# A two-layer graph convolution: the rank of an edge by a minimum over a marked row, not by a product with a one-hot and a sum

### What is the reference?

```python
def gcn_conv(x, W, b, row, col, num_nodes):      # 25,000 nodes, 250,000 edges
    h = x @ W
    ...                                          # self loops are appended to row and col
    deg = segment_sum(ones, col_sl)
    dinv = rsqrt(maximum(deg, 1.0))
    norm = dinv[row_sl] * dinv[col_sl]
    msg = h[row_sl] * norm[:, None]
    return segment_sum(msg, col_sl) + b

h1 = gcn_conv(emb, W1, b1, row, col, NTOKEN)
lookup = gcn_conv(h1, W2, b2, row, col, NTOKEN)
return lookup[r_input]                           # 102,400 rows of 64
```

### What does the change do?

The diagonal of the triangle that counts earlier partitions is -65536, so that after the first pair of matmuls the one rank of a row that belongs to the edge's own block is lower than all others by a mark. VectorE reads that minimum straight from PSUM; a mask on the column takes the mark off. The other triangle has +65536 on its diagonal and takes the mark back out of the table, and a third matrix, the identity, adds the edge itself. The product `picked` and its instruction are gone; the matmuls after the read are four for a batch where they were two, and stand later in TensorE's order.

```diff
-        before = sb("before", [P, P], F16)
-        not_before = sb("not_before", [P, P], F16)
+        before = sb("before", [P, P], BF16)
+        after = sb("after", [P, P], BF16)
+        itself = sb("itself", [P, P], BF16)
...
-        blk_onehot = sb("blk_onehot", [P, W8, NB], F16)
-        picked = sb("picked", [P, W8, NB], F32)
+        blk_onehot = sb("blk_onehot", [P, W8, NB], BF16)
...
+            for triangle, mark in ((before, -MARK), (after, MARK)):
+                pool.affine_select(out=triangle[:, :], in_=triangle[:, :], compare_op=ALU.not_equal, fill=float(mark),
+                                   base=0, pattern=[[1, P]], channel_multiplier=-1).then_inc(triangles_made, 1)
...
             def rank_rest(s):
 
                 pe.wait_ge(rank_step, s * RANK + 1)
-                for h in range(2):
-                    last = add(rank_ps[:, h, :], not_before[0:EP, :], halves[0:EP, h, :])
+                for counted_by in (after, itself):
+                    for h in range(2):
+                        last = add(rank_ps[:, h, :], counted_by[0:EP, :], halves[0:EP, h, :])
                 last.then_inc(rank_advanced, 1)
...
             def both(s, g, odd, more=True):
...
                     multiply_visit(0, g, k, odd)
                     place_column(s, k)
-                    if more and k == 0:
+                    if more and k == 2:
                         rank_rest(s + 1)
...
-            def pick_ranks(s):
+            def least_ranks(s):
+
                 dve.wait_ge(rank_summed, s + 1)
-                dve.tensor_tensor(picked[E, :, :].rearrange("p (h j) n -> p h (j n)", h=2), rank_ps[E, :, :],
-                                  blk_onehot[E, :, :].rearrange("p (h j) n -> p h (j n)", h=2), ALU.mult).then_inc(rank_step, 1)
-
-            def sum_ranks(s):
-                dve.wait_ge(rank_step, s * RANK + 1)
-                with nc.allow_low_precision(reason="one whole number among zeros"):
-                    dve.tensor_reduce(place_i[E, 0, :], picked[E, :, :], AX.X,
-                                      ALU.add).then_inc(rank_step, 1)
+                with nc.allow_low_precision(reason="a whole number"):
+                    dve.tensor_reduce(place_i[E, 0, :].rearrange("p (h j) -> p h j", h=2),
+                                      rank_ps[E, :, :].rearrange("p h (j n) -> p h j n", n=NB), AX.X,
+                                      ALU.min).then_inc(rank_step, 1)
...
-                dve.tensor_scalar(tcol[E, b, :], place_i[E, 0, :], 7, None, ALU.logical_shift_right).then_inc(rank_step, 1)
+                dve.tensor_scalar(tcol[E, b, :], place_i[E, 0, :], 7, RW - 1, ALU.logical_shift_right,
+                                  ALU.bitwise_and).then_inc(rank_step, 1)
...
-BOTH = [("blocks",), ("target", 0), ("column", 0), ("late add", 4), ("target", 1), ("pick",), ("late add", 5), ("column", 1),
-        ("target", 2), ("sum",), ("late add", 6), ("column", 2), ("cut",), ("late add", 7), ("column", 3), ("load",),
+BOTH = [("blocks",), ("target", 0), ("column", 0), ("late add", 4), ("target", 1), ("late add", 5), ("column", 1),
+        ("target", 2), ("least",), ("late add", 6), ("column", 2), ("cut",), ("late add", 7), ("column", 3), ("load",),
```

More of the change, by code:

```diff
@@ L75 @@
 NOWHERE = 600.0
+MARK = 1 << 16
 assert NT % ET == 0 and CV <= RW and CB * W8 * CHUNKS == EC and CB + TURN < VB and GROUPS % 2 and (VB - GROUPS) % 2 == 0 and CHUNKS * VB % 2 and NB == HIGH and BN == LOW
@@ L81 @@
 assert 3 * EC <= HISTW + CHUNKS * SLOTS <= RINGT * FEAT - SLOTS and RINGT <= P and CHUNKS * GB * P < 1 << 15
+assert CV * P < MARK and MARK // P % RW == 0
 assert CB % 2 == 0 and GROUPS == CB - 1 and LOOPED * STEPS + 4 == CB - 2
@@ L182, in build @@
         by_group = distance[0:HIGH, :].bitcast(F32)
-        sign_half = picked[0:HIGH, :, :].rearrange("p j n -> p (j n)")[:, 0:LOW + 1]
+        sign_half = sb("sign_half", [HIGH, LOW + 1], F32)[:, :]
         summed = dec[0][0:HIGH, 0:2 * CHUNKS * W8].rearrange("p (a c j) -> p a c j", a=2, c=CHUNKS)
@@ L287, in build @@
         GATHERS = CHUNKS * GB
-        RANK = 6
+        RANK = 5
         DEC = 9
@@ L365, in _ @@
                                base=0, pattern=[[1, P]], channel_multiplier=-1).then_inc(triangles_made, 1)
-            pool.affine_select(out=not_before[:, :], in_=ones[:, :], compare_op=ALU.is_ge, fill=0.0,
+            pool.affine_select(out=after[:, :], in_=ones[:, :], compare_op=ALU.is_gt, fill=0.0,
                                base=0, pattern=[[-1, P]], channel_multiplier=1).then_inc(triangles_made, 1)
+            pool.affine_select(out=itself[:, :], in_=ones[:, :], compare_op=ALU.is_equal, fill=0.0,
+                               base=0, pattern=[[1, P]], channel_multiplier=-1).then_inc(triangles_made, 1)
+            pool.wait_ge(triangles_made, 3)
+            for triangle, mark in ((before, -MARK), (after, MARK)):
+                pool.affine_select(out=triangle[:, :], in_=triangle[:, :], compare_op=ALU.not_equal, fill=float(mark),
+                                   base=0, pattern=[[1, P]], channel_multiplier=-1).then_inc(triangles_made, 1)
             for r in range(2):
@@ L572, in _ @@
             pe.wait_ge(w12_copied, 2)
-            pe.wait_ge(triangles_made, 2)
+            pe.wait_ge(triangles_made, 5)
             pe.matmul(onehot_ps, zeros[:, 0:HIGH], ramp[:, 0:HROW], start=True, stop=False, skip_group_check=True)
@@ L702, in sort_batch @@
                 place_column(s, 0)
+                place_column(s, 1)
                 rank_rest(s + 1)
-                place_column(s, 1)
                 pe.wait_ge(emb_loaded[b], i * 16 + 16)
@@ L719, in place_batch @@
                     place_column(s, j)
-                    if j == 0:
+                    if j == 1:
                         rank_rest(s + 1)
@@ L984, in block_onehots, with cut_places, cast_places @@
                            edge_hi[E, bass.ds(s * (2 * W8), 2 * W8)].rearrange("p (j r) -> p j r", r=2)).then_inc(blk_onehots, 1)
-            def pick_ranks(s):
+            def least_ranks(s):
                 dve.wait_ge(rank_summed, s + 1)
-                dve.tensor_tensor(picked[E, :, :].rearrange("p (h j) n -> p h (j n)", h=2), rank_ps[E, :, :],
-                                  blk_onehot[E, :, :].rearrange("p (h j) n -> p h (j n)", h=2), ALU.mult).then_inc(rank_step, 1)
-            def sum_ranks(s):
+                with nc.allow_low_precision(reason="a whole number"):
+                    dve.tensor_reduce(place_i[E, 0, :].rearrange("p (h j) -> p h j", h=2),
+                                      rank_ps[E, :, :].rearrange("p h (j n) -> p h j n", n=NB), AX.X,
+                                      ALU.min).then_inc(rank_step, 1)
+            def cut_places(s, b):
                 dve.wait_ge(rank_step, s * RANK + 1)
-                with nc.allow_low_precision(reason="one whole number among zeros"):
-                    dve.tensor_reduce(place_i[E, 0, :], picked[E, :, :], AX.X,
-                                      ALU.add).then_inc(rank_step, 1)
-            def cut_places(s, b):
+                dve.tensor_scalar(place_i[E, 1, :], place_i[E, 0, :], P - 1, None, ALU.bitwise_and).then_inc(rank_step, 1)
+                dve.tensor_scalar(tcol[E, b, :], place_i[E, 0, :], 7, RW - 1, ALU.logical_shift_right,
+                                  ALU.bitwise_and).then_inc(rank_step, 1)
+            def cast_places(s):
                 dve.wait_ge(rank_step, s * RANK + 2)
-                dve.tensor_scalar(place_i[E, 1, :], place_i[E, 0, :], P - 1, None, ALU.bitwise_and).then_inc(rank_step, 1)
-                dve.tensor_scalar(tcol[E, b, :], place_i[E, 0, :], 7, None, ALU.logical_shift_right).then_inc(rank_step, 1)
-            def cast_places(s):
-                dve.wait_ge(rank_step, s * RANK + 3)
                 dve.tensor_copy(prt16[E, :, :], place_i[E, 1, :].unsqueeze(2).broadcast_to([EP, W8, 2])).then_inc(rank_step, 1)
             def partition_onehots(s, b):
-                dve.wait_ge(rank_step, s * RANK + 5)
+                dve.wait_ge(rank_step, s * RANK + 4)
                 dve.wait_ge(pieces_ready, s * (2 * W8) + (PIECE_CREDIT - 2 * W8))
@@ L1101, in first_places @@
                 block_onehots(s)
-                pick_ranks(s)
-                sum_ranks(s)
+                least_ranks(s)
                 cut_places(s, 0)
@@ L1114, in sort_batch @@
                 column_onehot(s, 0, b)
-                pick_ranks(s + 1)
                 column_onehot(s, 1, b)
-                sum_ranks(s + 1)
+                least_ranks(s + 1)
                 column_onehot(s, 2, b)
@@ L1168, in both @@
                         block_onehots(s + 1)
[L1169 to L1172, removed]
+                    elif what == "least":
+                        least_ranks(s + 1)
                     elif what == "cut":
```

### Where does the old version spend its time?

One profiled execution on the slowest core, in us unless ns is written; L12 is line 12 of the kernel. 1 busy time (PEld: TensorE's weight loads), 2 busy tenths in 40 slices (PEclk: granted clock), 3 DMA queues, 4 the chain that ended last, 5 costly groups with the idle time before them and its releaser, 6 DMA issues.

```text
span 6973.8 us, 133704 instructions
## 1 busy us (share of the span) xinstructions
PE 5035.2 (72%) x27034; PEld 4251.7 (61%) x27035; DVE 4284.9 (61%) x14137; ACT 2098.6 (30%) x6145; POOL 4543.0 (65%) x4733
## 2 busy tenths in 40 slices
PE   6858788888888888899788888888888888100000
PEld 5633355755655665799788888888888888100000
DVE  8988899899889889767566555555555555000000
ACT  7957666566566566511100000000000011000000
POOL 0000377767767767777677777777777777677777
PEclk9989999899899999855555555555555555555555
DMA  0001111111111111111111111111111111111111
GB/s 14 0 18 39 27 25 25 27 21 25 26 21 25 26 20 25 26 36 41 37 26 26 26 26 26 26 26 26 26 26 26 34 39 39 45 53 53 53 53 52
DMA packets 184476, 210.96 MB, mean 30 GB/s; under 512 B 81356, under 2 KB 100182, under 8 KB 184336
## 3 DMA queue, kind: packets, MB, share of 16 engines
q0 software_dynamic: 151040, 154.97, 11.3%
q1 hardware_dynamic: 15280, 35.45, 1.3%
q10 hardware_dynamic: 18016, 19.05, 0.9%
HBM read 163.62 MB, written 45.54 MB: 30 GB/s over the span
## 4 chain that ended last, share of the span: by engine, by line
PE 34%; POOL 25%; issue 19%; DVE 14%; DMA 6%; DVEq 3%; ACT 0%; POOLq 0%; SPq 0%; ACTq 0%
PE ps L656 24%; POOL scratch L371 14%; POOL acc L404 11%; PE ps L561 9%; DMA scratch<-table,source 5%; DVE late L1016 3%; DVE place_i L994 3%; DVE acc L1037 2%; DVE hi_onehot L829 2%; DVE late L1027 1%; DVE picked L988 1%; PE ps L709 1%; DVE prt_onehot L829 0%; DVEq L1035 0%; DVEq L1027 0%
## 5 line engine op out<-in xcount | busy, mean ns | idle before, releaser
L371 POOL DMA_INDIRECT scratch<-table,source x3920 | 3785.5, 966 | 2154.1 <-issue 1104.5
L656 PEld LDWEIGHTS ps<-scratch,late 128*128 128x128 f32 x19520 | 3685.6, 283 | 766.2 <-issue 643.7
L656 PE MATMUL ps<-scratch,late 128*128 x19520 | 3723.5, 368 | 455.6 <-SPq L336 259.6
L1037 DVE TENSOR_TENSOR acc<-acc,ps 128x128 f32 x4880 | 1357.8, 278 | 1250.9 <-PE ps L656 1225.9
L1027 DVE TENSOR_SCALAR late<-ramp,target 128x256 f32<-128x256 f16 x4392 | 1654.2, 377 | 162.1 <-issue 95.0
L457 ACT ACTIVATE late<-prt_onehot,scratch 125x128 f16<-125x128 f16 x4000 | 1214.7, 387 | 699.6 <-DVE prt_onehot L829 600.0
L561 PE MATMUL ps<-late 125*128 125x488 f16 x4000 | 1125.1, 372 | 164.6 <-DVE late L1016 164.5
L404 POOL DMA_INDIRECT acc<-lookup,scratch x800 | 754.7, 943 | 267.4 <-issue 243.5
L533 ACT ACTIVATE acc<-acc,dinv (+1 forms) x196 | 57.5, 340 | 2441.9 <-DVE acc L1037 2441.9
L1016 DVE TENSOR_SCALAR late<-ramp,tcol 125x488 f16<-125x488 f16 x2000 | 685.0, 350 | 0.0
L561 PEld LDWEIGHTS ps<-late 125*128 125x128 f16 x4000 | 363.7, 113 | 314.7 <-DVE late L1016 203.7
(11 more groups left out here) (145 smaller groups left out, 1079.1 us busy)
## 6 DMA issues: line engine op xcount, KB each, us to landing
scratch<-table,source POOLq DMA_INDIRECT x3920, 2.5
out<-acc SPq DMA_DIRECT2D x40, 640.0 KB, 3.0
acc<-lookup,scratch POOLq DMA_INDIRECT x800, 2.4
table<-acc SPq DMA_DIRECT2D x49, 128.0 KB, 2.5
table<-acc ACTq DMA_DIRECT2D x49, 128.0 KB
lookup<-acc ACTq DMA_DIRECT2D x49, 128.0 KB
late<-embT ACTq DMA_DIRECT2D x47, 128.0 KB, 2.7
scratch<-edge_index SPq DMA_DIRECT2D x2, 976.6 KB
```

The source lines that it names most:

```text
L371: pool.indirect_dma_start(out=place, out_offset=None, in_=table[r], in_offset=bass.IndirectOffsetOnAxis(ap=source[:, t:t + 1], axis=0)).th ...
L656: last = pe.matmul(visit_ps[odd * W8 + k][:, n * FEAT:(n + 1) * FEAT], target_onehot[:, odd * W8 + k, n * P:(n + 1) * P], row, start=True, ...
L1037: dve.tensor_tensor(dst, dst, visit_ps[odd * W8 + k].rearrange("p (n f) -> p n f", f=FEAT), ALU.add).then_inc(visits_added, 1)
```

### How long did it take before?

| | |
|---|---|
| Median of 3 runs | 6993.59 us |
| Profiled execution, its own time | 6975.57 us |
| Span of its trace | 6973.8 us |
| TensorE busy | 5035.2 us (72%) |
| VectorE busy | 4284.9 us (61%) |
| GpSimd busy (issuing indirect DMAs) | 4543.0 us (65%) |
| ScalarE busy | 2098.6 us (30%) |
| Chain that ended last | TensorE 34%, GpSimd 25%, issue 19%, VectorE 14%, DMA 6% |

### What was expected?

VectorE was taken to set the pace where the change acts, with GpSimd's gathers next. 49 us before the first gather and 140 us beside the visits, together about 190 us, gave 6805 us, range 6760 to 6885.

### Faster or slower?

The edit saved 1.3% of the run time.

The kernel takes 6901.71 us, the median of 4 runs (6897.69 to 6903.9), against 6996.85 us for the kernel before in the same comparison: a ratio of 0.9866, 95% interval 0.9849 to 0.9883. It is 95 us faster, half of what was forecast, and above the range.

What follows compares the result with a forecast made beforehand.

Steps and rivals of the forecast that it cites:

- VectorE sets the pace before the change, and the product lies on that path: Beside the visits VectorE is busy 442.85 of 500 us, in order; removing the product takes 244 us off it, all in the sort.
- The reduction stays at about 0.96 us when it reads PSUM: In the sort, the reduction keeps its about 0.96 us; reading PSUM may add a little.
- TensorE can take in the added matmuls, and its wait for the read goes: Two more matmuls a batch, at most 0.34 us each; TensorE's wait, 94.2 us in weight loads alone, should go.
- 140 us from the four chunks visited beside the sort: Of the 195 us that 200 batches give VectorE over four chunks, 140 us were expected to shorten the kernel.
- a cap of 212 us: Most that GpSimd's gathers can follow over four chunks: at most 53 us a chunk, from 547 us to 494 us.
- 0.64 us a batch came, where 0.7 had been put down: Expected saving a batch in the four chunks beside the visits, with added matmuls and handshakes: some 0.7 us.
- a floor of 1.26 us a gather: GpSimd's gathers beside the sort, 1.40 us each, could fall to the second pass's 1.26 us, where nothing is sorted.
- the 112.3 us of waits for the ring: GpSimd's waits for the ring between 1300 and 3000 us, taken as the slack by which gathers can follow the sort.
- 49 us from the fifty batches before the first gather: Fifty batches before the first gather each lose the 0.975 us product, 49 us, all of it on the path.

### Why the prediction had the side right and the size wrong

The main cause of the measured outcome: beside the visits (the multiplying of one chunk's gathered rows while the next chunk is sorted) the kernel passed from one bound to the next. The product of 0.975 us a batch left VectorE, the sort went faster, GpSimd's waits for a free place in the ring of gathered rows from 1300 to 3000 us fell from 112.3 to 14.3 us, and from there on the indirect gathers, one every 1.326 us, set the pace. The sort's last read of ranks came 136 us earlier, but the last gather only 77.9 us; what the sort gained beyond that was not passed on, and TensorE now waited for landed gathers, 59.0 us in that stretch. Two measurements show it: with 7 of 8 gathers in three chunks the kernel before stayed where it was (6980.85 us, ratio 0.9993), and the changed kernel fell from 6901.71 to 6755.59 us. With fewer gathers the change is thus worth 225 us, and with all of them 95 us.

- **VectorE sets the pace before the change, and the product lies on that path: right, as far as was tested.** Leaving out gathers there only lengthened GpSimd's waits for the ring, from 111.1 to 284.5 us between 1300 and 2800 us, and without the product the sort ended earlier. No run separates the product's time on VectorE from TensorE's waits for it, which went with it.
- **The reduction stays at about 0.96 us when it reads PSUM: right**, 967 ns against 958 ns, and the bf16 one-hots kept their rate (median 555 ns against 556 ns).
- **TensorE can take in the added matmuls, and its wait for the read goes: right beside the visits.** One further pair a batch beside the visits left the time at 6899.47 us.
- **140 us from the four chunks visited beside the sort, under a cap of 212 us: the step that failed.** The saving on the sort was about right: 0.64 us a batch came, where 0.7 had been put down. What was wrong is that the gathers could follow it. The cap was worked out from a floor of 1.26 us a gather, taken from the second pass, where nothing is sorted. Beside the sort, with GpSimd hardly ever waiting for the ring, the gathers of the changed kernel come every 1.326 us: the instruction takes 1.010 us and not 0.943 us. It had been longer there before the change too (357.55 us for 358 gathers, 0.999 us), so that the prediction's own rows spoke against the floor. A chunk's 392 gathers can fall from 547 to 392 x 1.326 = 520 us, not to 494, and only three of the four chunks could fall at all: the first took 516 us before and 523 us after, since GpSimd waited only 6.6 us for the ring there. The prediction had nearly the right slack in its hands, the 112.3 us of waits for the ring, and called it the same thing as the 212 us, which it was not: 212 also counted on shorter gathers. In the profiled executions the waits of all gathers for the ring fell by 102.5 us, the gathers grew by 26.5 us and other waits by some 5 us: 70.6 us in place of 140.
- **49 us from the fifty batches before the first gather: the second step that failed.** The first gather started only 7.3 us earlier (793.2 to 785.9). There VectorE scales the embedding's rows in each batch, and TensorE multiplies them behind the rank matmuls, which wait for the read of the ranks and are four now and not two. Before, they could start behind the product, and the reduction ran beside TensorE; now they start behind the reduction. So the embedding's matmuls start 1.79 us behind the start of the read, where it was 1.88 us: TensorE's way was hardly shorter. VectorE's wait for the embedding's matmuls rose from 0.32 to 1.38 us a batch, and the way from the read to the scaling fell from 3.17 to 3.09 us. With the embedding's matmuls put ahead of the rank matmuls it was 2.01 us, the first gather started at 735.0 us, and the kernel took 6848.78 us: 53 us less than the change as it stands. So about what the prediction had put down for this stage was hidden by the order on TensorE.

70.6 and 7.3 us make the 77.9 us by which the profiled execution is shorter; the 95 us of the medians differ from that by the scatter of single runs (those of before lie between 6985.06 and 7000.94 us, its profiled one at 6975.57 us).

TensorE's granted clock fell with its new waits. From 1800 to 2300 us it was 0.91 of the full 2.4 GHz, where it had been 0.96; in the changed kernel with fewer gathers it was 0.93, and with spare work on VectorE 0.95 and 0.94, runs in which the waits for landings had nearly gone. Short stretches at 1.2 GHz come and go there: behind a wait of 4.23 us for landings, to 2143.96 us, two column matmuls take 1.02 us, and from 2150.18 us 0.58 us again. The Trainium skill, in "TensorE: Matmul & The Clock Gate" under "HAM oscillation — how this bites in real kernels", describes this pattern, a matmul loop that waits for a DMA, is throttled and starts the next stretch slow; the trace agrees. The lower clock did not hold up the gathers that set the pace: GpSimd waited for TensorE 14.3 us from 1300 to 3000 us, and never longer than 0.3 us.

What makes a gather longer beside the sort can be counted in the traces, from 1300 to 2800 us. In the changed kernel the 107 gathers that start during the reduction from PSUM, and the 165 that start while VectorE is idle, take 0.944 us, as in the second pass. The 100 that start during the partition one-hots, an instruction with two SBUF inputs, take 1.356 us in the mean; each ends 0.81 to 0.84 us behind that instruction, so the earlier in it they start, the longer they are. Those that start during the other one-hots are longer by less, 1.00 to 1.13 us in the mean. The Trainium skill, in "GPSIMD Engine Reference" under "Specifications", says that GpSimd's SBUF interfaces are shared with VectorE and that instructions with two SBUF inputs, or in a 2-port mode, contend for them; the trace agrees for this instruction. The amount of such work does not decide by itself: a further one-hot instruction with two SBUF inputs in each batch left the gathers shorter, 0.988 us in the mean, and a reduction from PSUM of nearly the same length did the same, because fewer of them started early in the partition one-hots. All that the gathers took over 0.944 us adds up to 78 us in the changed kernel and to 53 us with the further one-hots, and 23 of the 25 us between lie in the gathers that start there. In the kernel before they were 66 of 1070; from that kernel to the changed one the sum grew by 21 us, 18 of them in these gathers. Open is why they start there more often after the change: no run moved that moment alone.

### What carries over to other kernels?

Before counting the time that a faster engine saves, read what the next engine takes in the same stage, chunk by chunk: its own waits for the engine that is made faster are the cap (here 112 us in one view, and almost none in the first chunk), while its rate in another stage, where less runs beside it, is too good. In an in-order queue, look at who stands behind the instruction that is moved or doubled: here the saving of one stage vanished because unrelated matmuls stood behind those that wait for the read. Leaving out part of the next engine's work, in the kernel before and in the kernel after, tells in two runs which of them sets the pace in each.

### What did the runs show of the hardware that was not expected?

An indirect gather of 128 rows is no constant, and what it takes is decided by when it starts. Its instruction on GpSimd took 0.944 us where VectorE was idle or reducing from PSUM at its start, and up to 1.42 us where VectorE had just begun a one-hot of 125x1024 in f16 that reads two SBUF tensors: it then ended 0.81 to 0.84 us behind that one-hot. The mean was 0.943 us in the second pass, 1.010 us beside the sort in the changed kernel, and 0.988 us when VectorE was given about 0.7 us more work a batch. More work on an engine that is not the bottleneck left the kernel no slower (6871.1 and 6874.33 us against 6901.71 us).
